# Attention's inverse lengths by a power on GpSimd, and the final norm inside the second FFN

### What is the reference?

```python
def l2norm(t):
    return t / jnp.clip(jnp.linalg.norm(t, axis=-1, keepdims=True), 1e-12)

def _layer(x, wqkv, qs, ksc, wo, lg, lb, w1, b1, w2, b2):
    h = shift_token(x)                 # second half of the channels from the token before
    q, k, v = jnp.split(h @ wqkv, 3, axis=-1)      # 8 heads of 64
    q = l2norm(q) * qs
    k = l2norm(k) * ksc
    q, k = rotary_xpos(q, k)
    o = local_attention(q, k, v)       # q times 8; windows of 64 tokens, each sees itself and the one before
    x = x + o @ wo
    h = shift_token(x)
    h = (h - mu) / jnp.sqrt(var + 1e-05) * lg + lb
    a, g = jnp.split(h @ w1 + b1, 2, axis=-1)
    return x + (a * jax.nn.gelu(g, approximate=False)) @ w2 + b2

x = _layernorm(x + _L0_attn_ref(x, ...), axis=-1)   # selective scan
x = _layernorm(x + _L0_ffn_ref(x, ...), axis=-1)    # two of the layers above
```

### Which lines change?

Three things. In attention the sum of squares is written beside a constant floor of 1e-24, one reduction takes the larger of the two, and GpSimd raises it to the power -0.5; the two clamps, the reciprocal, both ScalarE functions and the sum of logarithms go, and the factor 8 moves from the exponential's bias into the rotation tables of q. The final norm's own stage goes: GpSimd adds the block's input to x after the second attention, the second FFN's last addition writes the norm's input `fin`, TensorE turns each pair's rows behind the FFN step of the next pair, VectorE takes means and centres, ScalarE takes the sums of squares, and after the last pairs the scales are computed and the rows multiplied, even pairs on GpSimd, odd ones on VectorE, and stored. In the scan's block the column before each sequence becomes a product of a PSUM column with zero instead of a copy from SBUF. The three functions named `last_norm` are removed whole, and so are their calls.

```diff
-        ss = fsb("ss", [128, 2 * HEADS])
-        ssi = fsb("ssi", [128, 2 * HEADS])
-        ssc = fsb("ssc", [128, 2, 2 * HEADS])
-        lns = fsb("lns", [128, 2, 2 * HEADS])
-        lsum = fsb("lsum", [128, 2 * HEADS])
+        ss = fsb("ss", [128, 2 * HEADS, 2])
+        floored = [fsb(f"floored{k}", [128, 2 * HEADS]) for k in range(2)]
...
+        fin = [fsb(f"fin{k}", [128, T]) for k in range(2)]
+        rows = fsb("rows", [128, PAIRS, XB, D])
+        row_sum = fsb("row_sum", [128, XB])
+        less_row = fsb("less_row", [128, XB])
+        dev = fsb("dev", [128, XB, D])
+        dev_sum = fsb("dev_sum", [128, PAIRS, XB])
+        row_rstd = fsb("row_rstd", [128, PAIRS, XB])
...
-        fps(s1, "of_pV", [128, T])
+        pR = fps(s1, "pR", [128, XB, D])
...
+            for n in range(PAIRS):
+                sp.wait_ge((even_rows, odd_rows)[n % 2], n // 2 + 1)
+                sp.dma_start(o_pairs[n], rows[:, n]).then_inc(stored, 16)
+            sp.wait_ge(stored, 16 * PAIRS)
...
-            def last_norm(k):
...
+                def turn(n):
+                    pe.wait_ge(Q["x_updated"], Q0["x_updated"] + n + 1)
+                    if n == 0:
+                        pe.wait_ge(LNS["log_variance"], PAIRS * DEPTH)
+                    else:
+                        pe.wait_ge(rows_centred, n)
+                    for b in range(XB):
+                        mm = nc.tensor.transpose(pR[:, b, :], fin[n % 2][:, 128 * b:128 * b + 128], ident[:])
+                    mm.then_inc(fin_turned, 1)
                 down(0, 0)
                 down(0, 1)
-                step(1)
-                with pe.Fori(2, PAIRS) as i:
-                    step(i)
-                down(PAIRS - 1, NC - 1)
+                if l < DEPTH - 1:
+                    step(1)
+                    with pe.Fori(2, PAIRS) as i:
+                        step(i)
+                    down(PAIRS - 1, NC - 1)
+                else:
+                    for i in range(1, PAIRS):
+                        step(i)
+                        turn(i - 1)
+                    down(PAIRS - 1, NC - 1)
+                    turn(PAIRS - 1)
...
-                def lengths_ln(t):
-                    act.wait_ge(A["length_factors"], A0["length_factors"] + t + 1)
-                    if not below(t, 1):
-                        act.wait_ge(A["log_summed"], A0["log_summed"] + t)
-                    nc.scalar.activation(lns[:], ssc[:], ACT.Ln).then_inc(A["factor_logs"], 1)
-                def lengths_exp(t, j):
-                    act.wait_ge(A["log_summed"], A0["log_summed"] + t + 1)
-                    if not below(t, XB):
-                        act.wait_ge(A["k_unit"], A0["k_unit"] + t - XB + 1)
-                    nc.scalar.activation(rn[j][:], lsum[:], ACT.Exp, scale=-0.5, bias=half_ln8[:]).then_inc(A["inverse_length"], 1)
...
-            def last_norm(k):
...
+                def row_squares(n):
+                    act.wait_ge(rows_centred, n + 1)
+                    if n > 0:
+                        act.wait_ge(dev_squared, n)
+                    for b in range(XB):
+                        mm = nc.scalar.activation(dev[:, b, :], rows[:, n, b, :], ACT.Square, accum_out=dev_sum[:, n, b:b + 1])
+                    mm.then_inc(dev_squared, 1)
+                def row_scales(k, a, b):
+                    act.wait_ge(dev_squared, b)
+                    nc.scalar.activation(row_rstd[:, a:b], dev_sum[:, a:b], ACT.Ln, scale=1.0 / D, bias=eps[:]).then_inc(row_logs, 1)
+                    act.wait_ge(row_logs, k + 1)
+                    nc.scalar.activation(row_rstd[:, a:b], row_rstd[:, a:b], ACT.Exp, scale=-0.5).then_inc(rstd_rows, 1)
...
+                if l < DEPTH - 1:
+                    with act.Fori(2, PAIRS) as i:
+                        step(i, False)
+                else:
+                    for i in range(2, PAIRS):
+                        step(i, False)
+                        if i < PAIRS - 1:
+                            row_squares(i - 2)
+                    nc.scalar.preload_act_table_set("natural_log_exp_and_others")
+                    row_squares(PAIRS - 3)
+                    row_squares(PAIRS - 2)
+                    row_scales(0, 0, PAIRS - 1)
+                    row_squares(PAIRS - 1)
+                    row_scales(1, PAIRS - 1, PAIRS)
...
-                nc.vector.tensor_copy(second_half(n, 3)[:, :, 0:1], second_half(n, 0)[:, :, 0:1])
+                nc.vector.tensor_scalar(second_half(n, 3)[:, :, 0:1], seqs(pW[:, 1, :])[64:128, :, 0:1], 0.0, None, ALU.mult)
...
+            nc.vector.memset(ss[:, :, 1], LEN_MIN)
...
-                def lengths(t):
+                def lengths(t, k):
                     dve.wait_ge(A["squared"], A0["squared"] + t + 1)
-                    nc.vector.tensor_reduce(ss[:], qk_sq[:].rearrange("p c (h d) -> p (c h) d", d=HD), AX.X, ALU.add
+                    nc.vector.tensor_reduce(ss[:, :, 0], qk_sq[:].rearrange("p c (h d) -> p (c h) d", d=HD), AX.X, ALU.add
                         ).then_inc(A["squares_summed"], 1)
                     dve.wait_ge(A["squares_summed"], A0["squares_summed"] + t + 1)
-                    if not below(t, 1):
-                        dve.wait_ge(A["factor_logs"], A0["factor_logs"] + t)
-                    nc.vector.tensor_scalar(ssc[:, 0, :], ss[:], 2.0 ** -60, 2.0 ** 60, ALU.max, ALU.min
-                        ).then_inc(A["sum_clamped"], 1)
-                    dve.wait_ge(A["sum_clamped"], A0["sum_clamped"] + t + 1)
-                    nc.vector.reciprocal(ssi[:], ssc[:, 0, :]).then_inc(A["clamped_inverse"], 1)
-                    dve.wait_ge(A["clamped_inverse"], A0["clamped_inverse"] + t + 1)
-                    nc.vector.scalar_tensor_tensor(out=ssc[:, 1, :], in0=ss[:], scalar=LEN_MIN, in1=ssi[:],
-                                                   op0=ALU.max, op1=ALU.mult).then_inc(A["length_factors"], 1)
-                def log_sum(t):
-                    dve.wait_ge(A["factor_logs"], A0["factor_logs"] + t + 1)
-                    if not below(t, 1):
-                        dve.wait_ge(A["inverse_length"], A0["inverse_length"] + t)
-                    nc.vector.tensor_tensor(lsum[:], lns[:, 0, :], lns[:, 1, :], ALU.add).then_inc(A["log_summed"], 1)
+                    if not below(t, 2):
+                        dve.wait_ge(A["inverse_length"], A0["inverse_length"] + t - 1)
+                    nc.vector.tensor_reduce(floored[k % 2][:], ss[:], AX.X, ALU.max).then_inc(A["sums_floored"], 1)
...
-            def last_norm(k):
...
+                def final_x(n):
+                    dve.wait_ge(Q["down_chunk"], Q0["down_chunk"] + NC * (n + 1))
+                    dve.wait_ge(x_summed, n + 1)
+                    if n >= 2:
+                        dve.wait_ge(fin_turned, n - 1)
+                    nc.vector.scalar_tensor_tensor(out=seqs(fin[n % 2][:]), in0=seqs(pO[:]), scalar=f["b2"][:, 0:1],
+                                                   in1=x0T[:, 2 * n:2 * n + 2, :], op0=ALU.add, op1=ALU.add
+                                                   ).then_inc(Q["x_updated"], 1)
+                def row_means(n):
+                    dve.wait_ge(fin_turned, n + 1)
+                    nc.vector.tensor_reduce(row_sum[:], pR[:], AX.X, ALU.add).then_inc(rows_summed, 1)
+                    dve.wait_ge(rows_summed, n + 1)
+                    nc.vector.tensor_scalar(less_row[:], row_sum[:], -1.0 / D, None, ALU.mult).then_inc(mean_ready, 1)
+                    dve.wait_ge(mean_ready, n + 1)
+                    nc.vector.tensor_tensor(rows[:, n], pR[:], less_row[:].unsqueeze(2).to_broadcast([128, XB, D]), ALU.add
+                                            ).then_inc(rows_centred, 1)
+                def row_norm(n):
+                    dve.wait_ge(rstd_rows, n // (PAIRS - 1) + 1)
+                    nc.vector.tensor_tensor(rows[:, n], rows[:, n], row_rstd[:, n].unsqueeze(2).to_broadcast([128, XB, D]), ALU.mult
+                                            ).then_inc(odd_rows, 1)
+                def step(i):
                     gated(i, 0)
-                    if not first:
+                    if l < DEPTH - 1:
                         add_x(i - 1)
+                    else:
+                        final_x(i - 1)
                     gated(i, 1)
+                    if l == DEPTH - 1 and i > 1:
+                        row_means(i - 2)
                     gated(i, 2)
 
                 gated(0, 0)
@@ -1527,17 +1438,27 @@
                 norm_center(l, PAIRS - 1)
                 gated(0, 1)
                 gated(0, 2)
-                step(1, False)
-                step(2, False)
+                step(1)
+                step(2)
                 norm_out(l, PAIRS - 1)
-                with dve.Fori(3, PAIRS) as i:
-                    step(i, False)
-                add_x(PAIRS - 1)
+                if l < DEPTH - 1:
+                    with dve.Fori(3, PAIRS) as i:
+                        step(i)
```

(145 more changed lines are left out.)

### Where does the old version spend its time?

How to read it: one execution, slowest core, us unless ns; L and a number is a source line. 1 busy time by engine, 2 the same in 40 slices (tenths; PEclk the granted TensorE clock), 3 DMA queues, 4 the chain that set the end, 5 groups by cost and what they waited for, 6 DMA issues and landing times. The chain is left out here.

```text
span 1318.1 us, 23652 instructions
## 1 busy us (share of the span) xinstructions
PE 1186.2 (90%) x8036; PEld 642.7 (49%) x8122; DVE 1088.7 (83%) x1201; ACT 898.1 (68%) x2178; POOL 714.5 (54%) x399
## 2 busy tenths in 40 slices
PE   5899898989898888599999998897899999998996
PEld 2444444444444443256666666432566666665332
DVE  3899999999999997599999997245899999983455
ACT  2877576767676673288888898432688898986325
POOL 1687777778786875266666555000666556651000
PEclk8899898999998999799999999899999999999999
DMA  6330303122121200411000000000111000000002
GB/s 181 119 126 12 137 9 128 48 89 79 58 81 48 96 32 0 84 28 26 23 24 16 24 21 18 8 0 2 25 26 25 24 22 24 24 17 2 0 0 64
DMA packets 41721, 58.26 MB, mean 44 GB/s; under 512 B 7386, under 2 KB 28612, under 8 KB 41668
## 3 DMA queue, kind: packets, MB, share of 16 engines
q1 hardware_dynamic: 41668, 57.57, 14.5%
HBM read 40.51 MB, written 2.36 MB: 33 GB/s over the span
## 5 line engine op out<-in xcount | busy, mean ns | idle before, releaser
L1593 POOL TENSOR_TENSOR hb<-hb,csb 128x1024 f32<-128x1024 f32 x128 | 300.8, 2358 | 109.8 <-DVE hb L1249 109.7
L1249 DVE TENSOR_TENSOR_SCAN hb<-dA,pB 128x1024 f32<-128x1024 f32 x128 | 291.4, 2284 | 10.5 <-PE pB L532 4.8
L551 PE MATMUL pY<-hb,ident 128*128 128x512 f32 x512 | 243.3, 598 | 0.6 <-POOL hb L1593 0.6
L1637 POOL TENSOR_TENSOR P<-P,rs 128x1024 f32<-128x1024 f32 x64 | 121.4, 1897 | 216.8 <-DVE rs L1413 216.8
L1624 POOL TENSOR_TENSOR qk<-t 128x1024 f32<-128x1024 f32 x64 | 155.0, 2423 | 127.2 <-DVE t L1372 127.2
L1105 ACT ACTIVATE P<-P,rn 128x128 f32<-128x128 f32 x512 | 198.2, 395 | 2.6 <-DVE P L1405 2.6
L953 ACT ACTIVATE dA<-delta,nA 128x510 f32<-128x510 f32 x256 | 165.2, 709 | 11.8 <-DVE hb L1249 7.5
L685 PE MATMUL pA<-wqkv,hT 128*128 128x512 f32 x256 | 129.4, 630 | 25.6 <-ACT qk_sq L1065 18.9
L551 PEld LDWEIGHTS pY<-hb,ident 128*128 128x128 f32 x512 | 96.4, 194 | 95.8 <-issue 86.4
L1240 DVE TENSOR_TENSOR pB<-du,pB 128x1024 f32<-128x1024 f32 x96 | 116.6, 1214 | 15.2 <-PE pB L535 11.3
L1105 ACT ACTIVATION_READ_ACCUMULATOR P<-P,rn 128x1 f32 x512 | 99.4, 194 | 0.0
(11 more groups left out here) (166 smaller groups left out, 2483.2 us busy)
## 6 DMA issues: line engine op xcount, KB each, us to landing
csb<-c_rows SPq DMA_DIRECT2D x64, 512.0 KB, 4.4
Vm<-V SPq DMA_DIRECT2D x64, 128.0 KB, 2.3
hT<-xT SPq DMA_DIRECT2D x64, 64.0 KB, 1.8
xin<-in_L_attn_x SPq DMA_DIRECT2D x8, 256.0 KB, 2.9
x0T<-xT SPq DMA_DIRECT2D x2, 1024.0 KB, 11.5
out<-fout SPq DMA_DIRECT2D x8, 256.0 KB, 2.3
wqkv<-in_L_ffn_wqkv SPq DMA_DIRECT2D x2, 768.0 KB
w1f<-in_L_ffn_w SPq DMA_DIRECT2D x2, 341.0 KB
```

The lines of the kernel that those rows point to most:

```text
L551: mm = nc.tensor.matmul(pY[:, q // NG, :], ident[:], hb[HB[q]][:, k, :], start=False, stop=(q % NG == NG - 1 and k == 1), skip_group_check ...
L1249: nc.vector.tensor_tensor_scan(hb[HB[q]][:].rearrange("p k t -> p (k t)"), dA[q % NDA][:].rearrange("p k s t -> p (k s t)"), pB[:, q % 2]. ...
L1593: nc.gpsimd.tensor_tensor(hb[HB[q]][:], hb[HB[q]][:], csb[:, q % NG], ALU.mult).then_inc(hc_done, 1)
L1637: nc.gpsimd.tensor_tensor(P[j][:], P[j][:], rs[j % 2][:].unsqueeze(2).to_broadcast([128, HEADS, 128]), ALU.mult).then_inc(A["p_normalised" ...
```

### How long did it take before?

| what | value |
|---|---|
| median of 3 runs | 1320.41 us (1317.85 to 1320.69) |
| the profiled execution | 1320.02 us, span 1318.1 us |
| busy over the span | PE 90%, DVE 83%, ACT 68%, POOL 54% |
| attention, 900 to 1180 us, mean of L1388 (reciprocal) and of L1397 (sum of logarithms), DVE | 0.253 and 0.439 us |
| attention, 900 to 1180 us, mean of L1637 and of L1632, POOL | 1.897 and 1.050 us |
| second FFN, first chunk of `hid` (L1505) of two pairs in a row, start | 1258.12 and 1266.15 us |
| final norm, first and last DVE row, start | 1283.05 and 1313.15 us |
| stores of `out` | 8 of 256 KB, 2.3 us each to landing |

### What was predicted before the run?

The prediction took TensorE as the limit in attention once VectorE is relieved, and in the second FFN at 8.03 us a pair. It summed 1320 - 19 (tail) - 11 (attention) = 1290 us, range 1273 to 1303.

### Did it help?

Run time went down by 5.1%.

The kernel after takes 1252.1 us (median of 4 runs, 1250.56 to 1253.24) against 1320.55 us for the kernel before: a ratio of 0.9485, with a 95% interval of 0.9469 to 0.9502, or 68 us less. Forecast were 1290 us and at least 1273. The profiled executions span 1318.1 and 1251.4 us, 66.7 us apart.

The account below looks back on a forecast made before the run.

Parts of the forecast that it names:

- attention term: Attention: VectorE work taken out gives back TensorE's idle time and a little of both layers' ramps, 11 us.
- the final norm's tail: After the second FFN's last addition: 35 us before, less 4 for transposes and 12 for the remaining chain, gives 19 us.
- TensorE's idle time: Attention: what can come back, 6.7 and 7.6 us in the two profiled stretches.
- a short power: Attention: GpSimd, busy 5.4 us of a tile of 8.6, has room for the power.
- steady pairs: Attention: TensorE gets nothing lighter; its steady tile costs it nearly the whole 8.6 us.
- The forecast's way to a slower kernel: Attention: power over 4 us a tile makes GpSimd the limit, over 9.4 us, ending near 1350 us; slower had chance 0.06.
- The transposes inside the FFN: Second FFN: seven groups of four transposes at 0.13 us each plus a switch, about 4 us.
- the forecast's allowance: Tail: the remaining chain takes 10 to 11 us, stores in one burst may make it 14; 12 was taken.
- The last product: Tail: the product in the chain after the logarithm and exponential takes 0.7 us.
- the eight stores: Tail: store and end take 3 us; 2 MB of stores in one burst may make the chain 14 us.

### Why was the prediction wrong?

The direction was right; the size was not, 30 us forecast and 68 us measured. That the whole came out faster than forecast says little for the sum: its attention term brought nothing, and a line that it left out brought more than the rest together. The main cause of the outcome is one instruction outside attention and norm. In the scan's block, VectorE copied two zeros in each of 64 partitions from SBUF to SBUF once for each of the 8 pairs of sequences. Six of these copies fell beside a chain of GpSimd instructions, took 5.7 us each and ended when the chain ended; the other two took 0.17 us. With a product of a PSUM column with zero in its place, and nothing else changed, the kernel took 1274.92 us in place of 1316.11 us: 41 of the 68 us.

1. **The zero column was not in the sum (missed, 41 us).** The forecast added up the final norm's tail and attention and put the scan's block at nothing without a reason; I had looked at no row of it. The row was there to be read: a copy of 64x2 elements with a median of 5.73 us, against 0.17 us at its last two places, and 30.8 us in which TensorE waited for what stands behind it, 1.4 us after the change. That the copy is held back by GpSimd, and not by its source, is shown by a kernel in which a reduction read the same column of SBUF beside an equally full GpSimd: 0.154 us each, and 1274.80 us in total. The Trainium skill, SBUF — State Buffer, section "Who interferes with whom", says that VectorE and GpSimd share a pair of SBUF ports, that a copy can take it and whoever issues first has it for the whole instruction, while a reduction never contends; the 5.72 us and the 0.154 us agree with that in kind. In length the trace goes further than one whole instruction: the copy waited through three GpSimd instructions in a row, one of 1.15 us and two of 4.64 us together, and ended only when GpSimd itself had to wait for VectorE. About 6 x 5.56 = 33 us are the copies' own; the other 8 us fit TensorE's clock, whose granted share fell from 1.00 before the first such wait, where TensorE was busy 9.95 of 10 us, to 0.65 in the 8 us behind it, a mean between its two levels of 2.4 and 1.2 GHz. That part is argued, not shown by a run of its own.

2. **Attention, 11 us forecast, 0 measured (wrong).** The step was that taking about 1.7 us per tile of 128 tokens off VectorE gives back TensorE's idle time, and that GpSimd, busy 5.4 us of a tile, has room for a short power. The power wasn't short: 2.98 us for 128x16. With the attention part alone the kernel took 1316.20 us, the kernel before beside it 1316.11 us. With the whole change but a subtraction in place of the power it took 1241.14 us, with the power 1252.28 us: the 11 us are really there once VectorE is relieved, and the power took them back (from the scan's end to the second attention's last addition, 682.7 to 683.5 us with attention as before, 682.7 with the power, 671.5 without). In the first tiles of each layer, where TensorE has nothing to project yet, a tile took 7.8 us with VectorE full before, 8.2 us with GpSimd full after, and 7.2 us without the power. In the steady pairs behind them TensorE is the limit before and after (34.8 and 34.5 us for four tiles), as was forecast, and without the power they take 34.5 us too: the power costs nothing there. The forecast's way to a slower kernel asked for a power of over 4 us against a mean tile of 8.6 us; it treated the stage as one, though its first tiles are shorter and have another limit.

3. **The tail, 19 us forecast, 22 to 23 us measured (right in kind, one term too dear).** From the last addition of the second FFN to the end it took 12.1 us in place of 35.1, where the forecast had 12 and 35. The transposes inside the FFN were taken at 4 us in all, and a pair grew only from 8.03 to 8.17 us; the second FFN as a whole grew by 0.4 us. With the final norm moved and nothing else changed, the kernel took 1293.90 us in place of 1316.11, 22.2 us less. Inside these 12 us two terms were too small and the forecast's allowance covered them. The last product, forecast at 0.7 us, was done 1.8 us after the last scale (1244.9 to 1246.7), behind others slowed by GpSimd's. And the eight stores, now in one burst, cost about 2 us: the end comes 4.7 us after the last product (1246.7 to 1251.4), where it had come 2.9 us after the last copy (1315.2 to 1318.1).

### What carries over to other kernels?

Before a change is priced, go through every line of its diff, the smallest ones too, and read the least, median and greatest duration of that instruction: a copy of two elements that takes 0.17 us or 5.7 us tells that something else holds it. In this kernel, with GpSimd full beside VectorE, the tiny SBUF-to-SBUF copy was better made as a reduction (0.154 us) or from a PSUM source (0.17 us). And when work moves to an engine with idle time, add up that engine's round in the leanest part of the stage, here the first tiles of a layer, not in the average tile.

### What did the runs show of the hardware?

- The power on GpSimd takes 2.91 us at the median for 128x16 float32 elements, the subtraction of the same operands 0.22 us; a product of 128x512 elements takes 1.04 us beside it.
- A VectorE copy between SBUF places waited through three back-to-back GpSimd instructions, until the first gap, and not just for the one in flight.
- In the tail of the kernel after, products of two SBUF operands on both engines slow each other: three of VectorE take 3.77 us, 0.88 to 1.52 us each, beside four of GpSimd in 5.37 us, where VectorE's same form had taken 0.69 us in the final norm before, with GpSimd idle. Three of GpSimd's four take 1.48 us; the one that ran mostly while VectorE read PSUM took 1.03 us. The lines of the timeline after:

```profile
1240.76 5.37 POOL L1599 TENSOR_TENSOR rows<-rows,row_rstd 128x512 f32<-128x512 f32 x4 [60.06 <-ACT row_rstd L1133]
```

```profile
1242.90 3.77 DVE L1420 TENSOR_TENSOR rows<-rows,row_rstd 128x512 f32<-128x512 f32 x3
```

- The eight stores of 256 KB, issued within 6 us, moved 283 to 290 GB/s once they ran together.
